# Half B's first layer norm behind step 1's weighting, its turns and router logits a step later, one copy on ScalarE

**Trace summary.** How to read it: one execution, slowest core, us unless ns; L and a number is a source line. 1 busy time by engine, 2 the same in 40 slices (tenths; PEclk the granted TensorE clock), 3 DMA queues, 4 the chain that set the end, 5 groups by cost and what they waited for, 6 DMA issues and landing times.

```text
span 615.4 us, 10501 instructions
## 1 busy us (share of the span) xinstructions
PE 569.5 (93%) x3592; PEld 498.9 (81%) x3592; DVE 441.7 (72%) x830; ACT 378.3 (61%) x882; POOL 426.2 (69%) x364
## 2 busy tenths in 40 slices
PE   6898899999999999999989896799999999999995
PEld 4657887988989889888878774678888888888884
DVE  2858989999899798998999888754444444444545
ACT  4799689868888678776997935275443232323223
POOL 3916866786788859974464897667996766676763
PEclk9999899999999999999999999989999999999998
DMA  6052355645766675665474564256443434333421
GB/s 245 1 153 63 86 154 104 170 96 145 166 136 149 144 162 138 158 143 129 99 208 88 147 157 128 87 154 183 154 149 86 120 112 115 109 108 95 118 68 68
DMA packets 40265, 78.40 MB, mean 127 GB/s; under 512 B 4532, under 2 KB 13116, under 8 KB 40092
## 3 DMA queue, kind: packets, MB, share of 16 engines
q1 hardware_dynamic: 34864, 60.11, 34.2%
q0 software_dynamic: 4736, 16.78, 14.1%
q10 hardware_dynamic: 620, 0.94, 0.7%
HBM read 58.94 MB, written 2.10 MB: 99 GB/s over the span
## 4 chain that ended last, share of the span: by engine, by line
PE 52%; DVE 20%; ACT 15%; issue 5%; POOL 4%; DMA 2%; SPq 0%; ACTq 0%; DVEq 0%; POOLq 0%
PE ring L1498 12%; PE ring L1500 12%; PE ring L1499 12%; DVE state L1166 6%; PE acc L1498 5%; PE acc L1499 5%; PE acc L1500 5%; DVE stage L1174 3%; ACT prob L799 2%; DVE pT_lo L1110 2%; ACT prob L808 2%; ACT prob L797 2%; DVE z_lo L1110 2%; ACT prob L806 1%; POOL dbu L481 1%
## 5 line engine op out<-in xcount | busy, mean ns | idle before, releaser
L1392 DVE TENSOR_TENSOR over_v_hi<-over_pT_hi,ring 128x512 f32<-128x512 f32 x56 | 38.4, 685 | 101.8 <-PE ring L1500 93.8
L514 POOL TENSOR_TENSOR dbu<-dtu,bc 128x1024 f32<-128x1024 f32 x32 | 82.5, 2579 | 22.9 <-DVE state L1166 19.3
L1498 PE MATMUL ring<-xT_hi,wqk_hi 128*128 128x512 f32 x208 | 84.1, 404 | 8.2 <-DVE over_v_hi L1392 3.9
L1002 ACT ACTIVATE over_pT_hi<-ring 128x512 f32<-128x512 f32 x56 | 33.4, 598 | 85.4 <-PE ring L1500 83.6
L1499 PE MATMUL ring<-xT_lo,wqk_hi 128*128 128x512 f32 x208 | 81.9, 394 | 0.0
L1500 PE MATMUL ring<-xT_hi,wqk_lo 128*128 128x512 f32 x208 | 81.8, 393 | 0.0
L1166 DVE TENSOR_TENSOR_SCAN state<-da,dbu 128x1024 f32<-128x1024 f32 x31 | 77.6, 2504 | 0.9 <-ACT da L814 0.9
L1405 DVE TENSOR_TENSOR over_v_hi<-over_v_hi,over_v_lo 128x512 f32<-128x512 f32 x54 | 60.0, 1114 | 12.9 <-DMA over_v_lo<-w_blocks 7.4
L1498 PE MATMUL ring<-xT_hi,over_u 128*128 128x512 f32 x144 | 57.3, 398 | 4.3 <-DVE v_lo L1110 1.7
L674 POOL TENSOR_TENSOR q_lo<-over_v_hi,q_hi 128x512 fp32r<-128x512 f32 x28 | 36.7, 1316 | 32.7 <-ACT q_hi L1009 32.7
L1174 DVE TENSOR_TENSOR stage<-state,bc 128x1024 f32<-128x1024 f32 x32 | 57.2, 1787 | 0.1
(11 more groups left out here) (229 smaller groups left out, 1984.1 us busy)
## 6 DMA issues: line engine op xcount, KB each, us to landing
bc<-bc_dram SPq DMA_DIRECT2D x64, 256.0 KB, 4.5
y<-stage POOLq DMA_DIRECT2D x31, 512.0 KB, 6.9
over_v_lo<-w_blocks SPq DMA_DIRECT2D x16, 512.0 KB
over_v_lo<-w_blocks SPq DMA_DIRECT2D x22, 256.0 KB
wqk_raw<-in_wqk SPq DMA_DIRECT2D x18, 256.0 KB, 4.0
wv_raw<-in_wf SPq DMA_DIRECT2D x14, 256.0 KB, 2.8
wqk_raw<-in_wf SPq DMA_DIRECT2D x14, 256.0 KB, 2.7
dt<-in_wf SPq DMA_DIRECT2D x12, 256.0 KB, 2.8
```

Source lines behind the costliest of these rows:

```text
L514: pool.tensor_tensor(dbu[:, s % 2, :].rearrange("p (m t) -> p m t", t=CH), dtu[:, :, half * CH:(half + 1) * CH], b_all[:, s, :].unsqueeze( ...
L1392: dve.tensor_tensor(hid[:, s], silu_g[:, s], bank(3 + 2 * c), ALU.mult).then_inc(hid_d, 1)
L1498: pe.matmul(dst, lhs[0], rhs[0], start=start and n == 0, stop=False, skip_group_check=True)
```

**Starting point.**

| | before |
|---|---|
| median of 3 executions | 622.42 us (619.44 to 623.82) |
| profiled execution | 617.5 us, its span 615.4 us |
| TensorE matmul busy | 569.5 us, 93% of the span |
| VectorE busy | 441.7 us, 72% |
| GpSimd busy | 426.2 us, 69% |
| ScalarE busy | 378.3 us, 61% |
| granted TensorE clock, mean | 0.992 |
| DMA | 78.40 MB, mean 127 GB/s |

**Task.**

```python
x = layernorm(x + attention(x, W_Q, W_K, W_V, W_O))            # 16 heads of 128
# scan: in_proj, 4-tap convolution, softplus(dt), 16 states, y = y + D*u
x = layernorm(x + swapaxes(scan(ctx) * silu(x)))               # the gate is silu(x)
logits = x @ router_w.T                                        # 16 experts
w = softmax(logits), all but the 4 largest set to 0
moe = sum over e of w[:, e] * ((silu(x @ gate_w[e].T) * (x @ up_w[e].T)) @ down_w[e].T)
shared = sigmoid(x @ se_gate_w.T) * (silu(x @ sg.T) * (x @ su.T) @ sd.T)
x = layernorm(x + moe + shared)
```

**Change tried.** VectorE no longer takes half B's statistics (stats) ahead of step 0's second hidden product. They follow step 1's weighting, and the norm's shift follows the last product with C. The residual of half A is copied into the accumulator by ScalarE, between step 1's two SiLUs, instead of by VectorE. ScalarE's first norm of half B moves from between step 1's SiLUs to step 2, around that step's first SiLU. The turn of y moves from step 3 to 4, the second norm from step 3 to the end of step 4, its turn, logits and routing from step 4 to 5, the turn of the routing weights from step 5 to 6. ScalarE takes the rounding of step 1's down tiles from GpSimd. The DMA queue issues a step's routing weights ahead of the raw gate and up tiles.

```diff
@@ -423,10 +423,10 @@
             for n in (6, 7):
                 load_down(n)
             for step in range(4, STEPS):
+                if step > 4:
+                    load_weights(step - 2)
                 for n in loads_of(step):
                     load_gate_up(n)
-                if step > 4:
-                    load_weights(step - 2)
                 for n in loads_of(step):
                     load_down(n)
             for step in (STEPS - 2, STEPS - 1):
@@ -640,7 +640,7 @@
                 pool.wait_ge(filled, PRE_UNITS + PAIR_UNITS * (PAIRS - 1) + HALF_UNITS + 1)
 
             def both_count(n):
-                return n + 1 if n < 4 else n + 5 - 2 * FULL0
+                return n + 1 if n < 2 else n + 3 - 2 * FULL0
 
             def split_gate_up(n, both):
                 k, i = raw_of(n), slot_of(n)
@@ -656,7 +656,7 @@
                 if both:
                     split(dn_raw[k], dn_hi[i], dn_lo[i], dn_h, dn_s, both_count(n))
                 else:
-                    lo_part(dn_raw[k], dn_hi[i], dn_lo[i], dn_act, dn_s, n - 3)
+                    lo_part(dn_raw[k], dn_hi[i], dn_lo[i], dn_act, dn_s, n - 1)
 
             def lo_part(raw, hi, lo, hi_sem, lo_sem, n):
                 pool.wait_ge(hi_sem, n)
@@ -669,10 +669,13 @@
 
             def lo_h(j, i):
                 for c in range(NC):
-                    s = slice(c * CH, (c + 1) * CH)
-                    pool.wait_ge(hhi_d, NC * j + c + 1)
-                    pool.tensor_tensor(h_lo[i][:, s], hidw[:, s], h_hi[i][:, s].bitcast(F32), ALU.subtract)\
-                        .then_inc(hlo_d, 1)
+                    lo_h_part(j, i, c)
+
+            def lo_h_part(j, i, c):
+                s = slice(c * CH, (c + 1) * CH)
+                pool.wait_ge(hhi_d, NC * j + c + 1)
+                pool.tensor_tensor(h_lo[i][:, s], hidw[:, s], h_hi[i][:, s].bitcast(F32), ALU.subtract)\
+                    .then_inc(hlo_d, 1)
 
             pool.wait_ge(ld_rw, 16)
             split(rw_raw[:, :, :], rw_hi[:, :, :], rw_lo[:, :, :], rw_h, rw_s, 1)
@@ -711,21 +714,23 @@
                 tail_head(a)
 
             lo_h(0, 0)
-            norm_scale(2, 1)
             pool.wait_ge(up_f, NC)
             for n in loads_of(2):
                 split_gate_up(n, False)
-            split_down(2, True)
+            split_down(2, False)
+            lo_h_part(1, 1, 0)
+            split_down(3, False)
             sum_part(2 * STATES - 2)
-            split_down(3, True)
+            lo_h_part(1, 1, 1)
+            norm_scale(2, 1)
             for step in range(2, STEPS):
                 if step > 2:
...
                     for n in loads_of(step):
                         split_gate_up(n, step >= FULL0)
-                lo_h(step - 1, (step - 1) % 2)
-                if step == 3:
-                    norm_scale(3, 1)
+                    if step == 5:
+                        norm_scale(3, 1)
+                    lo_h(step - 1, (step - 1) % 2)
                 pool.wait_ge(down_d, step - 1)
                 for n in loads_of(step):
                     split_down(n, step >= FULL0)
@@ -1021,9 +1026,12 @@
             def hi_down(step):
                 act.wait_ge(down_d, step - 1)
                 for n in loads_of(step):
-                    k = raw_of(n)
-                    act.wait_ge(ld_dn[k], raw_count(n))
-                    act.activation(dn_hi[slot_of(n)], dn_raw[k], ACT.Copy).then_inc(dn_act, 1)
+                    round_down(n)
+
+            def round_down(n):
+                k = raw_of(n)
+                act.wait_ge(ld_dn[k], raw_count(n))
+                act.activation(dn_hi[slot_of(n)], dn_raw[k], ACT.Copy).then_inc(dn_act, 1)
 
             pair_act(0, True, False, False)
             for p in range(1, LOOPED):
@@ -1044,27 +1052,34 @@
             hi_h(0, 0)
             hi_gate_up(2)
             silu_gate(1, 0)
-            norm1_silu(1)
-            norm1_x1(1)
+            for n in loads_of(1):
+                round_down(n)
+            act.wait_ge(acc_open, 2)
+            act.activation(acc[:, 0:TOK], x_res[:, 0:4, :].rearrange("p t d -> p (t d)"), ACT.Copy).then_inc(acc_set, 1)
             silu_gate(1, 1)
+            hi_h(1, 1)
             hi_gate_up(3)
-            hi_h(1, 1)
             for step in range(2, FULL0):
                 hi_down(step)
+                if step == 2:
+                    norm1_silu(1)
+                elif step == 5:
+                    hi_x2(1)
                 silu_gate(step, 0)
-                if step == 4:
+                if step == 2:
+                    norm1_x1(1)
+                elif step == 5:
                     copy_logits(1)
-                elif step == 5:
+                elif step == 6:
                     copy_groups(1)
                 silu_gate(step, 1)
-                if step == 3:
-                    norm2(1)
-                    hi_x2(1)
-                elif step == 4:
+                if step == 5:
                     route_exps(1)
                 if step + 2 < FULL0:
                     hi_gate_up(step + 2)
                 hi_h(step, step % 2)
+                if step == 4:
+                    norm2(1)
             with act.Fori(FULL0 // 2, STEPS // 2) as r:
                 for i in range(2):
                     for c in range(NC):
@@ -1378,10 +1393,9 @@
                                          in1=probs[:, ts, 0:EXPERTS], op0=ALU.is_equal, op1=ALU.mult)\
                    .then_inc(route, 1)
 
-            def set_acc(half):
-                dve.wait_ge(acc_open, half + 2)
-                dve.tensor_copy(acc[:, half * TOK:(half + 1) * TOK],
-                                x_res[:, 4 * half:4 * half + 4, :].rearrange("p t d -> p (t d)")).then_inc(acc_set, 1)
+            def set_acc_b():
+                dve.wait_ge(acc_open, 3)
+                dve.tensor_copy(acc[:, TOK:], x_res[:, 4:, :].rearrange("p t d -> p (t d)")).then_inc(acc_set, 1)
 
             def hidden(step, c, first=False):
                 s = slice(c * CH, (c + 1) * CH)
@@ -1410,12 +1424,9 @@
             for p in range(LOOPED, PAIRS):
                 pair_dve(p, False, p == PAIRS - 1, True)
 
-            stats(0, 1, out_proj)
             hidden(0, 1, True)
             for c in range(NC):
                 weigh_first(c)
-            set_acc(0)
-            norm_shift(1, 2)
             scan(0, 2 * STATES - 2)
             hidden(1, 0)
             times_c_of(2 * STATES - 2)
@@ -1424,28 +1435,30 @@
             dve.tensor_tensor_scan(state[:, 1, :], last_da.rearrange("p m b s -> p (m b s)"), dbu[:, 1, :], 0.0,
                                    ALU.mult, ALU.add).then_inc(scanned, 1)
             hidden(1, 1)
-            times_c_of(2 * STATES - 1)
             for c in range(NC):
                 weigh(1, c, 1, w_count(1))
+            stats(0, 1, out_proj)
+            times_c_of(2 * STATES - 1)
+            norm_shift(1, 2)
             for step in range(2, FULL0):
                 if step == HALF_STEPS:
                     for c in range(NC):
                         hidden(step, c)
-                    set_acc(1)
+                    set_acc_b()
                     for c in range(NC):
                         weigh(step, c, step % 2, w_count(step))
                 else:
+                    if step == 5:
+                        lo_x2(1)
                     for c in range(NC):
                         hidden(step, c)
                         weigh(step, c, step % 2, w_count(step))
-                        if step == 3 and c == 0:
+                        if step == 4 and c == 0:
                             stats(1, 1, turned)
                 if step == 2:
                     add_last()
                     gating(1)
-                elif step == 3:
-                    lo_x2(1)
-                elif step == 4:
+                elif step == 5:
                     route_shares(1)
                     route_top(1)
             with dve.Fori(FULL0 // 2, STEPS // 2) as r:
@@ -1787,21 +1800,21 @@
             gate_up(1, 1)
             for step in range(2, FULL0):
                 down(step - 2)
-                if step == 4:
+                if step == 5:
                     turn_x2(1)
                 gate_up(step, 0)
-                if step == 3:
+                if step == 4:
                     turn_y(1)
-                elif step == 4:
+                elif step == 5:
                     logits(1)
-                elif step == 5:
+                elif step == 6:
                     turn_weights(1)
+                gate_up(step, 1)
+                if step == 5:
+                    turn_logits(1)
                 elif step == 6:
                     pe.wait_ge(groups_d, 2)
                     open_acc(DK, 2 * DK)
-                gate_up(step, 1)
-                if step == 4:
-                    turn_logits(1)
             for i in range(2):
                 down(FULL0 - 2 + i)
                 gate_up_full(FULL0 + i, i)
```

**Forecast.** TensorE was taken as always busy from 405 to 600 us, so only its idle time between about 358 and 400 could be won. 12.4 us less 9.8 gave about 3 us: 619.2 us, range 613.5 to 624.5.

**Effect.** New time over old: 1.009, so slower.

The changed kernel took 625.43 us (median of 13, 622.46 to 632.27), the kernel before 619.44 us in the same series (616.87 to 623.82). The ratio of the two is 1.009, with a 95% interval of 1.0065 to 1.0115: 0.9% slower, about 5.6 us.

What follows compares the result with a forecast made beforehand.

Steps and rivals of the forecast that it cites:

- 12.4 us of TensorE's waits and lowered clock: Between about 358 and 400 us: 9.3 us of waits, some 1.7 of lowered clock, 1.4 waiting for the gated y.
- Its first part: Step 1's hidden, step 2's gate_up and step 1's down run without a gap to about 377 us, ScalarE's norm instructions gone.
- the norm, put in front of step 2's first SiLU: Step 2's first SiLU stands behind half B's first norm until 379 us, so step 3's gate_up waits some 3 us.
- The gating: 4.6 us on VectorE, still ending near 390 us; holds step 3's hidden, costing 2.2 us at gate_up of step 4.
- how much later the routing weights would come against the work that needs them: Before step 6: half B's routing weights come some 3 us later against TensorE, which is earlier.
- a wait of 2.4 us before down of step 6: Loads of w_blocks move to about 424 us with raw tiles queued behind them, so down of step 6 waits 2.4 us.
- 12.4 less 3, 2.2 and 2.2: The 12.4 us to be had, less waits at step 3's gate_up, at step 4's gate_up and for the second norm.
- The second norm: Half B's second norm stands behind step 4's last rounding, costing 2.2 us.
- the 9.8 us that were to come back: New waits set against the 12.4 us: some 3 us, 2.2, 2.2 and 2.4, from step 3's gate_up to step 6's down.
- The loads of the routing weights from HBM (w_blocks): On the DMA queue ahead of step 6: they move from 421.98 us to about 424.
- the raw gate and up tiles would now queue behind these loads: On the DMA queue: raw tiles follow the w_blocks loads, so that down of step 6 waits 2.4 us.
- The strongest other way that the prediction named: Step 6 waits fully for weights, raw tiles hold ScalarE, clock falls: 6 us more waits, 625.5 us; slower given 0.09.

**Why the prediction was wrong.**

**The main cause, measured.** Half B's routing weights go through HBM before step 6 can weigh: copy by ScalarE, write, load to all partitions, 13.1 us in the changed kernel. What covers this way is the time from the copy to the end of VectorE's work ahead of the weighing. Before, the order of the steps left 13.4 us for it (415.63 to 429.01 us). The change moved logits and routing one step later and left 4.5 us (424.18 to 428.67 us). VectorE stood for 8.64 us, TensorE for 5.4 us, and TensorE then ran on at half clock, which lost an estimated 2.4 us more. When the weights of the first half were taken for steps 6 and 7, so that nothing hung on this way, the changed kernel took 619.15 us instead of some 625 (ratio to the kernel before 0.998 instead of 1.009, so 6.7 us). With the routing alone moved later it took 622.68 us, against 616.08 us with the whole chain (turn of y, second norm, its turn, logits, routing) at its old place (ratios 1.005 and 0.9937, so 7 us). The profiled executions reached half A's first hidden product, which lies ahead of the change, between 353.33 and 358.81 us; from there to the end they took 262.1 us before, 268.7 with the change, 261.4 with the first half's weights, 266.3 with the routing alone late and 258.4 with the whole chain put back: the same ranking as by the ratios.

**The forecast of 619.2 us, with 613.5 to 624.5 as its range, missed.** It was counted down by 3 us from 622.42, the median of the first three executions; in the series of 13 the kernel before took 619.44 us, so a kernel without any change would have met it by luck. A gain of 3 us was forecast and a loss of 5.6 us came.

**The prediction held that 12.4 us of TensorE's waits and lowered clock were to be had, and that was right:** 10.9 us idle and 1.7 us of clock. Its first part came nearly as said. Without the first norm between them the hidden products of step 1 came at 363.66 and 369.13 us instead of 370.46 and 374.75, and TensorE's waits of 3.9 us for them went; one of 1.1 us for GpSimd's rest of a weight tile came. That the norm, put in front of step 2's first SiLU, would cost about 3 us was right: 3.2 us. The gating was to cost 2.2 us; at its place stood one wait of 1.4 us, for GpSimd's rest of a gate or up tile. The first norm's move alone, with ScalarE's copy and roundings, won about 4 us (614.74 against 620.02 us, ratio 0.9935).

**The failed step: how much later the routing weights would come against the work that needs them.** The prediction put it at some 3 us, as TensorE would be ahead by then, and so a wait of 2.4 us before down of step 6. Measured, they came 8.9 us later against that work, as the cover fell from 13.4 to 4.5 us, and the wait was 5.4 us. That is the length of a step: in the kernel before VectorE took the second hidden product of step 5 at 418.31 us and that of step 6 at 427.18. A lead of TensorE does not give any of it back, since the routing starts from TensorE's own logits and moves along with the lead. In the four kernels with the routing late the copy started at 422.15, 424.18, 426.53 and 428.21 us, and the cover was 4.5 us in each; in the four with the routing at its old place it was 13.2 to 13.4 us. TensorE's lead was small besides. Hidden of step 5's second tile, before and after:

```profile
418.31 0.69 DVE L1392 TENSOR_TENSOR over_v_hi<-over_pT_hi,ring 128x512 f32<-128x512 f32 x1 [1.05 <-ACT over_pT_hi L1002]
```

```profile
417.48 0.69 DVE L1406 TENSOR_TENSOR over_v_hi<-over_pT_hi,ring 128x512 f32<-128x512 f32 x1 [2.69 <-PE ring L1513]
```

It is 0.8 us earlier, or 2.1 us if the later start (1.26 us) is taken off. By the prediction's own terms up to there (12.4 less 3, 2.2 and 2.2) it would have been 5.0 us.

**The second norm was mis-sized as well.** It was put at 2.2 us and took 4.7 us. It has to wait for the weighing of step 4's first tile, then for statistics, GpSimd's power and the shift, and stands behind the rounding of the second tile, which VectorE weighs after all that; it began at 405.52 us. The falls of the clock behind both long waits (2.1 and 2.4 us) were not in the sum at all. In place of the 9.8 us that were to come back there were 20.2 us of idle time and lowered clock, where 12.6 had been.

**The loads of the routing weights from HBM (w_blocks) were put at about 424 us, 2 us later than before; they began at 430.37, 8.4 us later.** That is the same error carried on, since the copy came 8.55 us later than before. From their issue to the weighing another 6.9 us went by, which the sum had not as a term of its own. Eight more loads followed them within 6 us, most of them held up by the same wait; the window from 435 to 440 us shows a DMA share of 0.93. From the issue of the write at 424.78 us to the first load that waited for it at 430.37 are 5.6 us. The Trainium skill (DMA: Bandwidth & Descriptors, Anatomy of one DMA — SWDGE (gpsimd) path) puts a DMA on that path at about 2 us of fixed cost plus its bytes at 436 GB/s; most of the fixed cost is the receipt of the write, which is heaviest for HBM. For the 440 KB of this write that is an estimate of 3 us, by that page. The write here went through ScalarE's queue, another path, and the 5.6 us measured decide.

**That the raw gate and up tiles would now queue behind these loads was true, and putting them first again gained nothing.** The queue stood 20.6 us, and ScalarE waited 10.9 us for a raw tile, but this ran beside the wait for the weights. With the queue's old order put back into the changed kernel it took 627.47 us (ratio 1.0155), no better. The same new order in the kernel before, alone, even made it 0.7% faster (616.22 against 620.02 us), which the prediction had not seen as a gain.

**The strongest other way that the prediction named was the one that came.** It said that step 6 would wait in full for the weights through HBM and that the clock would fall, 625.5 us, which lies outside its own range. The mechanism was this one, but its part about the raw tiles holding ScalarE was wrong, and the near agreement with 625.43 us is in part luck, since the 622.42 us that it started from were 3 us high.

**What to carry to other kernels.**

When a piece of work is moved a step later, add up the whole way from its result to its first reader, write to HBM, wait, issue and load included, and set it against the time that is left there; here 13.1 us had 13.4 us of cover and kept 4.5. Do not set a lead of the engine that starts the chain against this: the chain and its reader move with it, and the cover is set by the order of the steps. And when a queue or an engine is seen to stand before a wait, ask what else waits for the same event: taking the queue's wait away helped nothing while the weights were still under way.

**What the runs showed of the hardware.**

The granted clock did not follow from the length of the wait. In the changed kernel TensorE ran on at 1.00 after the wait of 3.2 us in step 2. The windows (length, then busy time and instructions of TensorE's matmuls and weight loads, VectorE, ScalarE, GpSimd, then clock, DMA share, GB/s):

```profile
380.00:385.00 5.00, 2.60 (x11) 2.15 (x12) 2.38 (x4) 5.00 (x12) 2.28 (x2) 1.00 0.67 227
385.00:390.00 5.00, 5.00 (x31) 4.45 (x31) 4.97 (x5) 3.79 (x8) 4.42 (x4) 1.00 0.34 107
```

With the first norm's move alone the clock fell around the same wait of 3.2 us, and again behind a second one of 2.6 us:

```profile
380.00:385.00 5.00, 1.83 (x8) 1.34 (x7) 1.68 (x3) 4.67 (x11) 3.40 (x4) 0.80 0.84 229
385.00:390.00 5.00, 2.88 (x10) 2.00 (x8) 4.84 (x5) 3.28 (x8) 3.30 (x2) 0.84 0.44 144
390.00:395.00 5.00, 4.49 (x19) 4.30 (x20) 3.93 (x11) 0.00 (x0) 0.18 (x1) 0.50 0.02 5
```

It also fell around the same 3.2 us in the four other kernels that have this wait, to 0.50 for a whole window in two of them. What made the changed kernel the exception stays open. So a wait can cost clock in one kernel and none in the next, which may be why parts that each win about 4 us do not add (no run shows it by itself).

A load's time from issue to landing went with the order of the queue. The raw gate and up tiles took 2.7 to 3.1 us (medians of 14 loads each over the whole execution) in the three kernels where the queue issues them ahead of the routing weights, and 5.5 to 6.1 us in the five where it issues them right behind. The kernel that differs from the one before in this order alone had 5.8 and 5.9 us against 2.7 and 2.8, and was faster all the same.
